# AdaLN and top-2 mixture of experts: slot tiles in pairs, weights split per tile, another order of shared and routed work

**Profile.** The page is one execution under the profiler, slowest core; times in us unless marked ns, Lnnn a source line. Parts: engine busy times, 40 slices in busy tenths (PEclk is TensorE's granted clock), DMA queues, the critical chain, the costliest instruction groups (busy, mean ns, idle before and its releaser), DMA issues.

```text
span 197.7 us, 3432 instructions
## 1 busy us (share of the span) xinstructions
PE 173.7 (88%) x1087; PEld 150.0 (76%) x1088; DVE 100.3 (51%) x259; ACT 83.9 (42%) x157; POOL 107.5 (54%) x116
## 2 busy tenths in 40 slices
PE   6799975992599999899898999889998979999991
PEld 6698855892578887777787778777886869888881
DVE  7769999771244445164335433544253445333371
ACT  8474880810145445154435342543353444432220
POOL 8388590511743575555575556655574752341960
PEclk9965896999589999999999999999999999999997
DMA  5999408999211111212111112011211120004962
GB/s 129 327 412 389 141 0 156 193 149 239 53 38 23 52 40 40 57 27 37 44 40 40 40 40 53 27 40 40 53 36 44 33 47 27 27 29 124 275 182 69
DMA packets 16441, 18.84 MB, mean 95 GB/s; under 512 B 1776, under 2 KB 12144, under 8 KB 16432
## 3 DMA queue, kind: packets, MB, share of 16 engines
q1 hardware_dynamic: 14000, 13.72, 26.2%
q0 software_dynamic: 2432, 5.01, 10.2%
HBM read 13.07 MB, written 5.65 MB: 95 GB/s over the span
## 4 chain that ended last, share of the span: by engine, by line
PE 38%; another core or an unknown queue 19%; DVE 16%; issue 12%; DMA 10%; SPq 2%; DVEq 1%
PE p_y L547 12%; DMA mod_rows<-rows 7%; PE p_ht L487 3%; PE p_ht L540 3%; DVE slot_weight L901 2%; DVE xt_lo L895 2%; DVE mod_lo L719 2%; PE p_gate L531 2%; DVE hidden L707 2%; PE p_gate L532 2%; PE p_gate L533 2%; PE p_up L531 1%; PE p_up L533 1%; PE p_up L532 1%
## 5 line engine op out<-in xcount | busy, mean ns | idle before, releaser
L375 POOL DMA_INDIRECT slot_in<-mod_rows,src_row x38 | 36.9, 970 | 44.6 <-DVE slot_weight L901 29.4
L381 POOL DMA_INDIRECT pair_rows<-y_row,dst_row x38 | 37.6, 989 | 19.0 <-issue 10.1
L547 PE MATMUL p_y<-wt_down,ht 128*128 x296 | 40.4, 279 | 5.5 <-DVE slot_weight L901 5.5
L547 PEld LDWEIGHTS p_y<-wt_down,ht 128*128 128x128 f32 x296 | 36.0, 191 | 8.5 <-issue 8.3
L907 DVE TENSOR_TENSOR hidden<-silu,p_up 128x512 f32<-128x512 f32 x38 | 26.1, 688 | 26.2 <-issue 10.5
L914 DVE TENSOR_SCALAR y_row<-p_y,slot_weight 128x128 f32<-128x128 f32 x37 | 13.0, 351 | 41.4 <-remote 27.3
L659 ACT ACTIVATE ht<-p_ht 128x512 f32<-128x512 f32 x38 | 22.8, 599 | 18.3 <-PE p_ht L540 15.4
L651 ACT ACTIVATE xt_hi<-p_x 128x128 fp32r<-128x128 f32 x38 | 10.5, 277 | 44.7 <-remote 22.4
L655 ACT ACTIVATE silu<-p_gate 128x512 f32<-128x512 f32 x38 | 22.7, 596 | 13.0 <-issue 7.1
L360 POOL TENSOR_TENSOR wt<-raw,wt 128x512 fp32r<-128x512 f32 x12 | 16.5, 1405 | 14.2 <-ACT wt L617 14.2
L540 PEld LDWEIGHTS p_ht<-ident,hidden 128*128 128x128 f32 x152 | 18.8, 140 | 6.0 <-DVE hidden L907 1.1
(11 more groups left out here) (135 smaller groups left out, 278.4 us busy)
## 6 DMA issues: line engine op xcount, KB each, us to landing
raw<-weights SPq DMA_DIRECT2D x8, 512.0 KB, 9.0
mod_rows<-rows SPq DMA_DIRECT2D x4, 516.0 KB, 11.8
rows<-pair_rows SPq DMA_DIRECT2D x8, 256.0 KB, 5.2
mod<-x_t SPq DMA_DIRECT2D x4, 256.0 KB, 4.4
wt_down<-weights SPq DMA_DIRECT2D x1, 1024.0 KB, 15.5
out<-acc SPq DMA_DIRECT2D x3, 256.0 KB, 2.7
slot_in<-mod_rows,src_row POOLq DMA_INDIRECT x38
pair_rows<-y_row,dst_row POOLq DMA_INDIRECT x38
```

The lines of the kernel that those rows point to most:

```text
L375: nc.gpsimd.indirect_dma_start(slot_in[:, n % RING, :], None, mod_rows[:, :], bass.IndirectOffsetOnAxis(src_row[:, n:n + 1], 0)).then_inc( ...
L381: nc.gpsimd.indirect_dma_start(pair_rows[:, :], bass.IndirectOffsetOnAxis(dst_row[:, n:n + 1], 0), y_row[:, n % RING, :], None).then_inc(y ...
L547: mm = nc.tensor.matmul(p_out[:, 0:H], ht[:, q % 2, c * P:(c + 1) * P], wt_down[:, bass.ds(e, 1), c * H:(c + 1) * H], start=c == 0, stop=c ...
```

**Starting point.**

| what | value |
|---|---|
| timed runs, median | 199.44 us |
| the profiled execution's own time / its span | 199.44 us / 197.7 us |
| TensorE busy (x1087) | 173.7 us, 88% of the span |
| TensorE weight loads | 150.0 us, 76% |
| VectorE busy (x259) | 100.3 us, 51% |
| ScalarE busy (x157) | 83.9 us, 42% |
| GpSimd busy (x116) | 107.5 us, 54% |
| mean granted TensorE clock | 0.943 |
| first turning of gathered slots / last down projection of a routed tile | 51.7 / 176.5 us |
| DMA | 18.84 MB, 95 GB/s over the span |

**Task.**

```python
# x (8, 256, 128), cond (8, 128); H = 128, DFF = 512, 7 routed experts, the best 2 of each token
def cond_ref(x, y, weight):
    ys = y * (1.0 / np.sqrt(np.float32(weight.shape[0])))
    d = jax.lax.rsqrt(jnp.einsum('bi,io->bo', ys * ys, weight * weight) + 1e-8)
    return jnp.einsum('bsi,io->bso', x * ys[:, None, :], weight) * d[:, None, :]

def swiglu(flat, gate_w, up_w, down_w):
    return jax.nn.silu(flat @ gate_w.T) * (flat @ up_w.T) @ down_w.T

def ffn_ref(x, ...):
    flat = x.reshape(-1, H)
    out = swiglu(flat, shared_gate, shared_up, shared_down)
    probs = jax.nn.softmax(flat @ router_w.T, axis=-1)
    top_vals, top_idx = jax.lax.top_k(probs, 2)
    top_vals = top_vals / (top_vals.sum(-1, keepdims=True) + 1e-09)
    combine = jnp.sum(jax.nn.one_hot(top_idx, 7) * top_vals[..., None], axis=1)
    routed = jnp.zeros_like(flat)
    for e in range(7):
        routed += combine[:, e:e + 1] * swiglu(flat, routed_gate[e], routed_up[e], routed_down[e])
    return (out + routed).reshape(x.shape)

x = x + ffn_ref(cond_ref(x, cond, cond_weight), ...)
```

**Modification.** The 38 slot tiles become 16 pairs (two tiles of the same expert, which share one projection) and 6 single tiles. A pair is projected with the weights as the stationary side and 256 slots moving, so its hidden columns come out on partitions and are not turned; a single tile is done as before. An expert's gate and up weights are split for each pair or single tile anew, two items ahead, into one of two staging buffers, high on ScalarE and low on VectorE; the experts' numbers are therefore read into registers on TensorE, ScalarE and VectorE. All loops over tiles are unrolled. The modulation makes rows of tokens directly, with the router's logits as seven more columns; the transposed form is made by TensorE afterwards. Rows are stored once, with both routing weights behind them, and the weight of a slot is picked on arrival; it is applied at the eviction of y by ScalarE (pairs) or VectorE (singles). 11 shared units stand ahead of the routed items and 5 behind them. The rings are longer (8 gathered tiles, 5 items of y, 4 hidden tiles), and the additions of the end are on VectorE instead of GpSimd.

```diff
-RING = 4
-UNROLL = 8
+STAY_WARM = 9
+SLOT_RING = 8
+Y_RING = 5
+GATHER_LEAD = 4
+HIDDEN_RING = 4
+STAGE_PARTS = 4
...
+    SLOT_TILES = (PAIRS + E * (P - 1)) // P
+    SINGLES = (E - 1) // 2 * 2
+    PAIR_TILES = (SLOT_TILES - SINGLES) // 2
+    ROUTED = PAIR_TILES + SINGLES
...
+    SINGLE_AT = [3, 7, 11, 15, 18, 21]
+    FRONT = 11
+    ITEMS = [("S", u) for u in range(FRONT)]
+    for r in range(ROUTED):
+        ITEMS.append(("T" if r in SINGLE_AT else "P", r))
+    ITEMS.extend(("S", u) for u in range(FRONT, BLOCKS * CHUNKS))
...
-        mod_rows = nc.dram_tensor("mod_rows", (PAIRS, ROW), F32, kind="Internal").ap()
+        mod_rows = nc.dram_tensor("mod_rows", (TOKENS, H + TOP_K), F32, kind="Internal").ap()
...
+            def three_products(p_out, w_hi, w_lo, x_hi, x_lo):
+                nc.tensor.matmul(p_out, w_hi, x_hi, start=True, stop=False)
+                nc.tensor.matmul(p_out, w_lo, x_hi, start=False, stop=False)
+                return nc.tensor.matmul(p_out, w_hi, x_lo, start=False, stop=True)
...
+            def project_pair(i, r):
+                pe.wait_ge(stage_lo_ready, STAGE_PARTS * (r + 1))
+                pe.wait_ge(xt_lo_ready, r + 1)
+                w, k = staged[r % 2], r % 2
+                for half in range(2):
+                    h = FIRST[i] + half
+                    banks_free(h)
+                    for p_out, at, ready in ((p_gate, 0, gate_ready), (p_up, DFF, up_ready)):
+                        for c in range(2):
+                            cols = slice(at + (2 * half + c) * P, at + (2 * half + c + 1) * P)
+                            mm = three_products(p_out[h % 2][:, c * 2 * P:(c + 1) * 2 * P], w[:, HI, cols],
+                                                w[:, LO, cols], xt_hi[:, k, :], xt_lo[:, k, :])
+                        mm.then_inc(ready, 1)
...
+            def down_pair(i, r, e):
+                pe.wait_ge(hidden_ready, FIRST[i] + 2)
...
+                for n in range(2):
+                    for c in range(CHUNKS):
+                        h, at = (FIRST[i] + c // 2) % HIDDEN_RING, c % 2 * 2 * P + n * P
+                        mm = nc.tensor.matmul(p_y[:, n * H:(n + 1) * H], hidden[:, h, at:at + P],
+                                              wt_down[:, bass.ds(e, 1), c * H:(c + 1) * H],
+                                              start=c == 0, stop=c == CHUNKS - 1)
+                mm.then_inc(y_summed, 1)
...
+            for i, (kind, n) in enumerate(ITEMS):
+                if kind == "S":
+                    project_shared(i, n)
+                elif kind == "P":
+                    project_pair(i, n)
+                else:
+                    project_single(i, n)
...
+                if kind != "S" and n + 1 < ROUTED:
+                    turn_slots(n + 1)
+                if kind != "S":
+                    experts.extend(experts_of(PLACE[n], 1))
+                if i >= 1:
+                    down(i - 1)
...
+            def stage_high(r, e):
+                if r >= 2:
+                    act.wait_ge(up_ready, FIRST[routed(r - 2) + 1])
+                nc.scalar.activation(staged[r % 2][:, HI, :], raw[:, bass.ds(e, 1), :], ACT.Copy)\
+                    .then_inc(stage_hi_ready, 1)
...
+            def take_y_pair(r):
+                act.wait_ge(y_summed, r + 1)
+                for n in range(2):
+                    if uses(r, n):
+                        act.wait_ge(y_scattered[r % Y_RING][n], 16 * uses(r, n))
+                act.wait_ge(slot_weight_ready, FIRST_WORK[r] + 2)
+                for n, m in enumerate(TILES_OF[r]):
+                    taken = nc.scalar.activation(y_row[:, r % Y_RING * 2 + n, :], p_y[:, n * H:(n + 1) * H], ACT.Copy,
+                                                 scale=slot_weight[:, m:m + 1])
+                taken.then_inc(y_taken, 1)
...
+            def stage_low(r, e):
+                dve.wait_ge(stage_hi_ready, r + 1)
+                for part in range(STAGE_PARTS):
+                    cols = slice(part * DOWN // STAGE_PARTS, (part + 1) * DOWN // STAGE_PARTS)
+                    nc.vector.tensor_tensor(staged[r % 2][:, LO, cols], raw[:, bass.ds(e, 1), cols],
+                                            staged[r % 2][:, HI, cols].bitcast(F32), ALU.subtract)\
+                        .then_inc(stage_lo_ready, 1)
...
+                if kind != "S":
+                    if n + 1 < ROUTED:
+                        slots_low(n + 1)
+                        weigh_slots(n + 1)
+                    if n + 2 < ROUTED:
+                        experts.extend(experts_of(PLACE[n + 2], 1))
+                        stage_low(n + 2, experts[n + 2])
...
+            def combine(b):
+                dve.wait_ge(s_taken, b + 1)
+                then_next(add_choice(0, b, block_tiles(b)))
+                add_choice(1, b, block_tiles(b)).then_inc(combined, 1)
...
+            combine(BLOCKS - 2)
+            after(added)
+            then_next(add_choice(0, BLOCKS - 1, block_tiles(BLOCKS - 1)))
+            for half in range(2):
+                add_choice(1, BLOCKS - 1, last_half(half)).then_inc(combined, 1)
```

More of the change, by code:

```diff
@@ L50, in adaln_moe @@
     SHARED = E
-    BATCH = cond.shape[1] - H - E
+    BATCH = cond.shape[1] - 2 * H - E
     SEQ = TOKENS // BATCH
@@ L152, in adaln_moe @@
         raw = sb("raw", [P, E + 1, DOWN])
-        wt = sb("wt", [P, E + 1, 2, DOWN], F32R)
+        w_shared = sb("w_shared", [P, 2, DOWN], F32R)
+        staged = [sb(f"staged{k}", [P, 2, DOWN], F32R) for k in range(2)]
         wt_down = sb("wt_down", [P, E + 1, CHUNKS * H])
[L157 to L160, removed]
+        slot_in = sb("slot_in", [P, SLOT_RING, H + TOP_K])
@@ L187, in adaln_moe @@
+        p_rows = [p_up[0], p_up[1], p_s, p_h, p_y, p_gate[1]]
+        p_spread = [p_gate[0], p_gate[1], p_h, p_y]
+        p_turned = [p_x, p_y, p_h, p_h]
+        p_last = [p_y, p_h]
+        assert ROW_GROUPS <= len(p_rows)
         cond_in = sem("cond_in")
         x_in = [sem(f"x_in{b}") for b in range(BLOCKS)]
-        weights_in = [sem(f"weights_in{i}") for i in range(E + 1)]
+        shared_in = sem("shared_in")
         shared_down_in = sem("shared_down_in")
+        raw_in = [sem(f"raw_in{i}") for i in range(E)]
@@ L272, in last_half, with shared_half, group_tiles, d_row_of @@
             return slice(TILES - (2 - half) * HALF, TILES - (1 - half) * HALF)
+        def shared_half(w, half):
+            return w.rearrange("p (k c) -> p k c", k=2)[:, :, half * 2 * P:(half + 1) * 2 * P]
+        def group_tiles(g):
+            return slice(g * GROUP, min((g + 1) * GROUP, TILES))
+        def d_row_of(i):
+            return p_spread[i // 2][:, i % 2 * H:(i % 2 + 1) * H]
+        def group_of_p(g):
+            n = min((g + 1) * GROUP, TILES) - g * GROUP
+            return p_rows[g][:, 0:n * W].rearrange("p (t c) -> p t c", c=W)
+        def rows_taken(engine, last_tile):
+            last = last_tile // GROUP
+            by_v = sum(g <= last for g in BY_VECTOR)
+            engine.wait_ge(rows_ready_a, last + 1 - by_v)
+            if by_v:
+                engine.wait_ge(rows_ready_v, by_v)
+        def hidden_free(engine, h):
+            i = max(i for i in range(len(ITEMS)) if FIRST[i] <= h)
+            kind, n = ITEMS[i]
+            if kind == "P":
+                engine.wait_ge(y_summed, n + 1)
+            elif kind == "T":
+                engine.wait_ge(ht_turned, SINGLE_AT.index(n) + 1)
+            elif n % CHUNKS == CHUNKS - 1:
+                engine.wait_ge(s_y_summed, n // CHUNKS + 1)
+            else:
+                engine.wait_ge(hidden_used, n - n // CHUNKS + 1)
         @block.sync
@@ L278, in _ @@
             for b in range(BLOCKS):
[L279 to L306, removed]
+                sp.dma_start(x_sb[:, b * N:(b + 1) * N], x_t[:, b * N:(b + 1) * N]).then_inc(x_in[b], 16)
+                if b == 1:
+                    sp.dma_start(raw[:, SHARED, :], weights[:, SHARED, 0:DOWN]).then_inc(shared_in, 16)
@@ new lines, in _ @@
+            sp.dma_start(wt_down[:, SHARED, :], weights[:, SHARED, DOWN:RAW]).then_inc(shared_down_in, 16)
+            for e in range(E):
+                sp.dma_start(raw[:, e, :], weights[:, e, 0:DOWN]).then_inc(raw_in[e], 16)
+                if e == 1:
+                    sp.dma_start(acc[:, :, :], x.rearrange("(t p) h -> p t h", p=P)).then_inc(residual_in, 16)
+            row_view = mod_rows.rearrange("(t p) h -> p t h", p=P)
+            rows_taken(sp, TILES - 1)
+            sp.wait_ge(weights_ready, 1)
@@ L307, in _ @@
+            for first in range(0, TILES, TILES // 2):
+                tiles = slice(first, first + TILES // 2)
+                sp.dma_start(row_view[:, tiles, :], rows[:, tiles, 0:H + TOP_K]).then_inc(rows_stored, 16)
+            sp.dma_start(wt_down[:, 0:E, :], weights[:, 0:E, DOWN:RAW]).then_inc(down_in, 16)
+            for r in range(ROUTED, ROUTED + Y_RING):
+                for n in range(2):
```

(182 more changed lines are left out.)

842 lines of the change are left out of this document (433 added, 409 removed).

**Outcome.** Run time went down by 3.3%.

The changed kernel takes 196.37 us (median of 12 runs, 192.01 to 204.81) against 199.66 us (197.6 to 202.8) beside it: a ratio of 0.967 with a 95% interval of 0.963 to 0.972. By the medians of all runs that is 3.3 us or 1.6% less, by the ratio 3.3%. The forecast was 169.5 us. Seven of the changed kernel's twelve runs lie 2 to 7% above the other five (192.01 to 193.13, 192.1 in the middle), and the ratio compares the undisturbed runs of both kernels alone.

The account below looks back on a forecast made before the run. TensorE was taken to bound the routed stage (busy 115.45 of 123 us). Terms 48 + 102 + 11.5 + 7.5 = 169 us of span, plus 1.7, were given as 170.5; the forecast was 169.5 us, range 162 to 179.

Parts of the forecast that it names:

- The start of the routed tiles: Ahead of the routed stage: routed tiles begin at 48 us instead of 54, though VectorE's routing chain grows.
- the single copy of the rows and the three more shared units: In the front: one row copy stored instead of two (a 14.80 us store); three units, about 2.3 us each, fill the wait.
- TensorE's work for a pair: In the routed stage: a pair needs 2.82 + 1.78 + 0.22 = 4.8 us of TensorE.
- The routed stage: 16 pairs at 5.2 us and 6 singles at 3.2 us take 102 us against 123.
- longer rings would remove most of the waits: In the routed stage: deeper rings should remove most scatter waits, part of why tiles averaged 3.2 us against 2.85 undisturbed.
- the 14 us of turnings: In the routed stage: paired tiles come out already turned, so 32 of 38 hidden-tile turnings go, some 14 us of TensorE.
- The strongest rival of the forecast: Staging as serial chain (ScalarE rounding, VectorE subtraction, register load): 1.9 us more per pair, 30 in all, 201 us; slower 0.03.
- The end: Behind the routed tiles: five shared units take 11.5 us instead of about 18; last additions and store 7.5 instead of 4.5.

**Why the prediction was wrong.**

The direction was right, the size was not: 169.5 us was forecast with 162 to 179 as range, and 196.4 us measured, a ratio of 0.967 to the kernel before where the forecast meant 0.85. The forecast's sum also has slips: 48 + 102 + 11.5 + 7.5 is 169, and with 1.7 it is 170.7, where it says 170.5 and then forecasts 169.5; they are 1 us of a miss of 27. By stages of the profiled execution:

- **The start of the routed tiles**: forecast 48 us instead of 54, measured 47.7. Right in number. That it was the single copy of the rows and the three more shared units is not shown: the kernel before began its routed tiles at 47.1 us, with two copies and eight units, when GpSimd's indirect transfers were replaced by direct ones and the down weights loaded later.
- **TensorE's work for a pair**: forecast 4.8 us for the engine alone. The second and the third pair take 4.8 us each (9.6 for two, TensorE busy 9.59). Right.
- **The routed stage**: forecast 102 us (5.2 a pair, 3.2 a single), measured 123.5 (125.0 from the first routed projection to the last routed down projection, less 1.5 of a shared projection in between). This is the whole miss, 21.5 us where the span is 21.3 longer than forecast. The kernel before took 122.7 us where this one took 125.0, so the stage gained nothing. The step that failed is that longer rings would remove most of the waits, which the forecast had taken for waits on scatters. They were not waits for buffers. A down sum that TensorE finished at 92.35 us was announced to ScalarE at 96.85, together with three later updates within 0.21 us, 1.2 us after GpSimd had ended a train of eight indirect transfers 0.30 us apart; and TensorE, with its updates unsent, slowed to a matmul every 0.73 us. The trains grew with the change: mostly four transfers in the kernel before, where a down sum came up to 2.1 us late, and up to eight here, where it came up to 5.2 us late. The longer rings let GpSimd run further ahead, so they may have made the loss larger; the changed kernel with short rings was not tried.
- **The cause, shown**: with both the 38 gathers and the 38 scatters made direct transfers from SyncE's queue and nothing else changed on TensorE, ScalarE or VectorE, the changed kernel took 162.7 us, and TensorE was busy 98.67 of the 99.3 us of the routed stretch (125.0 us in the changed kernel as it is). That is below the 102 us of the forecast, so its prices of a pair and a single hold where the updates are not held. With GpSimd's 76 transfers added back as idle ones, which no engine waits for, it took 199.8 us. With the scatters alone direct it took 167.5 us and with the gathers alone direct 165.5: GpSimd's trains then had one or two transfers in nearly all of the stretch, and down sums were announced within 0.4 us. A train of eight gathers alone, ahead of the routed tiles, still held an update 3.8 us. So it is the long unbroken train that costs, not one kind.
- **Where the expected gain went**: the kernel before loses time in the same way, but less. It took 184.1 us with direct transfers and 198.4 without; 8.4 us of the difference were in the routed stretch. Without indirect transfers the change saves 21 us (184.1 to 162.7), 15.0 of them in the routed stretch, about the 14 us of turnings that the forecast took away there; that is some 70% of the 30 us forecast in all. With them, TensorE is busy 9 us less in the stretch and idles 19.2 us instead of 7.5. What is left of the gain comes from the start and the end.
- **A second price of the breaks**: from 70 to 80 us of the changed kernel, where two breaks follow each other, TensorE was busy 4.59 us and its granted clock was 0.70 in the mean, at its lower level (1.2 GHz instead of 2.4) from 74.1 us. With direct transfers it was 1.00 all through the routed stretch, and TensorE was busy 98.67 us there for the same work that took it 105.81.
- **The strongest rival of the forecast**, a serial staging chain that adds 1.9 us to every pair, named the right order of loss for the wrong reason. With the experts' numbers fixed when the kernel was built, and so no register load and no computed address, it took 185.9 us, 9 to 10 us less, but the routed stretch shrank only from 125.0 to 123.1 us. Staging and register loads were unchanged in the kernel with direct transfers that took 162.7 us. Why removing the loads helps while the trains are there is open.
- **The end**: forecast 11.5 us of shared units and 7.5 us behind them, 19 us; measured 19.1 (172.7 to 190.3 us, and the 1.5 us of the shared projection before that), of which 7.0 stand behind TensorE's last matmul at 183.3. Right. The last transfers and the loads after them set it as much as the matmuls. Chain of the changed kernel at its end, in order of time:

```profile
171.23 0.96 POOL pair_rows L450
172.19 0.30 issue
172.49 0.95 POOL pair_rows L450
...
173.75 2.23 DMA pair_rows<-y_row,dst_row
...
177.62 5.99 DMA pair_in<-pair_rows
...
183.70 0.69 DVE acc L1082
```

ScalarE takes the y of the last pair only at 170.6 us, three scatters and the load of all rows follow, and the additions, moved to VectorE, begin at 183.7, just after TensorE has finished. The Trainium skill, page "DMA: Bandwidth & Descriptors", section "Anatomy of one DMA — SWDGE (gpsimd) path", says that such a transfer has a fixed cost of about 2 us, mostly for the receipt of the write; the 2.23 us here agree in length; what fills them no row shows.

What is open: why the updates are held. The trace shows when they are written, that the delay grows with the length of GpSimd's train and that they go out in a bunch about 1 us after it, not what blocks them. Whether a short pause after every second transfer, with both kinds still indirect, would be enough was not tried.

**What to carry to other kernels.**

When an engine begins long after its producer's last matmul and the profile calls the releaser remote, compare the end of the producer with the start of the waiter before you call it a wait for a buffer: here the producer's own update was late. Count indirect transfers of GpSimd as a load on TensorE's semaphores, and look at whether they form an unbroken train; making half of them direct recovered 25 to 31 us here. A gain worked out from TensorE's busy time holds only if the breaks in its chain are understood first, as here the cut of its work was cancelled by a toll that both kernels pay and the changed one pays more of.

**What the runs showed that was not expected.**

- 38 indirect transfers cost 3 to 5 us over none (165.5 and 167.5 against 162.7 us), 76 cost 30 to 34 (lowest runs 192.0 and 161.7, medians 196.4 and 162.7), and 76 that nobody waits for cost 37 (199.8). The cost is far from proportional: it goes with the length of the trains, of one or two transfers in the first case and of up to eight in the others.
- Held updates of TensorE leave in a bunch, four in 0.21 us, up to 5.2 us late (a down sum done at 114.21 us, announced at 119.38).
- With updates held, TensorE goes on for some 3 us and then issues one matmul in 0.73 us instead of 0.12.
